# Chunk numbers read in other places, and another order at the end of the first attention of a decoder layer

### What does this kernel compute?

```python
x = x + xattn(layernorm(x), ctx, bias, mask)   # 16 heads, up to 2048 keys a batch, softmax over keys
x = x + attn(layernorm(x))                     # 16 heads, clamped scores, probabilities, values
x = x + ffn(x)                                 # 8 experts, top 32 of 128 rows each, 512 -> 2048 -> 512
```

### What does the change do?

- VectorE reads a chunk's batch once or twice a chunk, behind a block reduction, and uses the register again; before, each use of a running row read it anew.
- In chunk 0 the value evacuation moves between the two halves of the maxima.
- The layer norm's negated mean no longer stands ahead of the variance: both are issued without a wait between them and counted on one semaphore. The reciprocals take three operations, not four.
- In the last two chunks: VectorE adds batch 0's cross projection and takes its statistics around the first half of the last maxima; ScalarE normalises it between the exponentials; TensorE turns it and projects its values between the turned probabilities, and splits cross projection 2 by parts. The value projection of batch 0 moves to the bank of the turned values, which are turned only once it is evacuated.
- Values of chunks move to other slots of `v_s`, as the new values of batches 0 and 1 come earlier. The split of one weight goes in four parts.

```diff
-        TURN_BANKS = [[6, 7, 5, 3], [6, 5, 6, 7], [0, 5, 1, 2], [4] * 4, [7, 2, 3, 1]]
-        V2_BANKS = [3, 0, 1, 4]
+        TURN_BANKS = [[6, 7, 5, 3], [6, 5, 6, 7], [4, 5, 1, 2], [4] * 4, [7, 2, 3, 1]]
+        V2_BANKS = [7, 0, 1, 4]
...
+            turned_last(prev)
             transposed(1, 1)
-            turned_last(prev)
             turned_out(last)
             exponents(last, 0)
             exponents(last, 1)
+            normed_cross(0)
             rescaling(last)
             exponents(last, 2)
+            transposed(2, 0)
+            exponents(last, 3)
             transposed(1, 2)
-            exponents(last, 3)
             turned_second(last)
             turned_last(last)
-            normed_cross(0)
             turned_out(last + 1)
-            transposed(2, 0)
             normed_cross(1)
...
-            def statistics(b, negate=False):
+            def statistics(b):
                 link(v.bn_stats(stats[:, b], x_s[:, b]))
                 link(v.bn_aggr(aggr[:, b], stats[:, b]))
-                if negate:
-                    negated_mean(b)
+                variance_and_mean(b)
+
+            def variance_and_mean(b):
+
                 v.tensor_scalar(rstd[:, b:b + 1], aggr[:, b, 1:2], EPS_LN, None, ALU.add).then_inc(var_ok, 1)
-
-            def negated_mean(b):
-
-                link(v.tensor_scalar(aggr[:, b, 0:1], aggr[:, b, 0:1], -1.0, None, ALU.mult))
+                v.tensor_scalar(aggr[:, b, 0:1], aggr[:, b, 0:1], -1.0, None, ALU.mult).then_inc(var_ok, 1)
...
-                link(v.tensor_scalar(norm_c[:, now], neg_max[:, now], 0.1 * MASKED, None, ALU.is_lt))
-                link(v.tensor_tensor(total[:, now], norm_c[:, now], total[:, now], ALU.mult))
+                link(v.scalar_tensor_tensor(total[:, now], neg_max[:, now], 0.1 * MASKED, total[:, now], ALU.is_lt, ALU.mult))
                 link(v.reciprocal(total[:, now], total[:, now]))
-                ins = v.tensor_tensor(norm_c[:, now], norm_c[:, now], total[:, now], ALU.mult)
+                ins = v.scalar_tensor_tensor(norm_c[:, now], neg_max[:, now], 0.1 * MASKED, total[:, now], ALU.is_lt, ALU.mult)
...
             def odd_chunk(t):
-                nm = running(neg_max, t)
-                maximum(t, nm, 0)
-                maximum(t, nm, 1)
+                block_maxima(t, 0)
+                b = chunk_b(dve, t)
+                nm = running(neg_max, b)
+                negated_maxima(t, nm, 0)
+                block_maxima(t, 1)
+                before = chunk_b(dve, t - 1)
+                negated_maxima(t, nm, 1)
...
-            def even_chunk(t):
-                nm = running(neg_max, t)
-                maximum(t, nm, 0)
+            def even_chunk(t, before):
+                block_maxima(t, 0)
+                b = chunk_b(dve, t)
+                nm = running(neg_max, b)
+                negated_maxima(t, nm, 0)
                 maximum(t, nm, 1)
...
             maximum(0, nm, 0)
+            v_evacuate(0, 0)
             maximum(0, nm, 1)
-            v_evacuate(0, 0)
...
+            dve.wait_ge(biased_ok, B)
+            cross_sum(0)
+            transposed(1, 1)
+            nm = running(neg_max, last_b)
             maximum(last, nm, 0)
+            dve.wait_ge(o_out, 1)
+            statistics(0)
             maximum(last, nm, 1)
             moved_maxima(last, nm)
...
             turned_probs(last, 0)
-            dve.wait_ge(biased_ok, B)
-            cross_sum(0)
-            transposed(1, 2)
+            transposed(2, 0)
+            cross_sum(1)
             dve.wait_ge(pt_mm, 4 * last + 3)
             v.tensor_copy(big_b[:, 2 * KC:3 * KC].rearrange("p h k -> p (h k)"), ps[:, 2]).then_inc(pt_dve, 1)
-            dve.wait_ge(o_out, 1)
-            statistics(0, True)
-            rescale(last, running(state, last))
-            add_sums(last)
-            cross_output(1)
-            transposed(2, 0)
-            add_values(last, last + 1)
+            rescale(last, running(state, last_b))
+            transposed(1, 2)
+            dve.wait_ge(o_out, 2)
+            statistics(1)
+            add_sums(last, running(total, last_b))
+            dve.wait_ge(in_sb, 32)
+            values_out(0)
+            add_values(running(state, last_b), last + 1)
...
             turn_probs(last, 0)
             turn_probs(last, 1)
+            pe.wait_ge(o_out, 1)
+            turn_batch(2, 0)
             cross_terms(1, (3,))
             turn_batch(1, 2)
             turn_probs(last, 2)
+            pe.wait_ge(tr_lo_ok[2], 1)
+            pe.wait_ge(summed, last)
+            values_terms(0, (0,))
+            turn_probs(last, 3)
+            values_terms(0, (1, 2, 3))
             pe.wait_ge(tr_lo_ok[1], 3)
-            pe.wait_ge(o_out, 1)
-            cross_terms(2, (0, 1))
-            turn_probs(last, 3)
+            values(last, 0, at_end=True)
+            cross_terms(2, (0,))
+            pe.wait_ge(v2_out, 1)
+            turn_values(last + 1)
+            cross_terms(2, (1,))
+            turn_batch(2, 1)
             cross_terms(2, (2, 3))
-            values(last, 0, at_end=True)
-            turn_batch(2, 0)
-            turn_values(last + 1)
-            values_project(0)
-            turn_batch(2, 1)
             turn_batch(1, 3)
             values_project(1)
             cross_project(3)
```

More of the change, by code:

```diff
@@ L417, in shifts @@
                 for b in range(B):
-                    pool.wait_ge(var_ok, n * B + b + 1)
+                    pool.wait_ge(var_ok, 2 * (n * B + b) + 1)
                     g.tensor_tensor(rstd[:, b:b + 1], rstd[:, b:b + 1], minus_half[:, b:b + 1], ALU.pow).then_inc(rstd_ok, 1)
                     pool.wait_ge(rstd_ok, n * B + b + 1)
+                    pool.wait_ge(var_ok, 2 * (n * B + b) + 2)
                     g.tensor_tensor(shift[:, b:b + 1], aggr[:, b, 0:1], rstd[:, b:b + 1], ALU.mult).then_inc(shift_ok, 1)
@@ L901, in link @@
                 dve.wait_ge(dchain, links[0])
-            def statistics(b, negate=False):
+            def statistics(b):
                 link(v.bn_stats(stats[:, b], x_s[:, b]))
                 link(v.bn_aggr(aggr[:, b], stats[:, b]))
-                if negate:
-                    negated_mean(b)
+                variance_and_mean(b)
+            def variance_and_mean(b):
                 v.tensor_scalar(rstd[:, b:b + 1], aggr[:, b, 1:2], EPS_LN, None, ALU.add).then_inc(var_ok, 1)
-            def negated_mean(b):
-                link(v.tensor_scalar(aggr[:, b, 0:1], aggr[:, b, 0:1], -1.0, None, ALU.mult))
+                v.tensor_scalar(aggr[:, b, 0:1], aggr[:, b, 0:1], -1.0, None, ALU.mult).then_inc(var_ok, 1)
             def normed_batch(b, done):
                 dve.wait_ge(rstd_ok, b + 1)
+                dve.wait_ge(var_ok, 2 * b + 2)
                 v.tensor_scalar(norm[:, b], x_s[:, b], aggr[:, b, 0:1], rstd[:, b:b + 1],
@@ L941, in _ @@
             dve.wait_ge(in_x[0], 16)
-            statistics(0, True)
+            statistics(0)
             dve.wait_ge(in_x[1], 16)
-            statistics(1, True)
+            statistics(1)
             dve.wait_ge(in_mask, 32)
@@ L948, in _ @@
             dve.wait_ge(in_x[2], 16)
-            statistics(2, True)
+            statistics(2)
             dve.wait_ge(in_x[3], 16)
-            statistics(3, True)
+            statistics(3)
             dve.wait_ge(place_mm, 1)
@@ L978, in v_evacuate @@
                 dve.wait_ge(v_mm, t + 1)
-                v.tensor_tensor(v_s[:, odd].rearrange("p (j g) d -> p j g d", j=STRIPS)[:, :, :, 0:DH],
+                v.tensor_tensor(v_s[:, 2 + odd].rearrange("p (j g) d -> p j g d", j=STRIPS)[:, :, :, 0:DH],
                                 heads((pv, pk)[odd][:]), heads(bv_b[:]), ALU.add).then_inc(v_out, 1)
@@ L1031, in _, with running, block_maxima @@
             prev = chunk_before_last(dve)
-            def running(tensor, t):
-                b = chunk_b(dve, t)
+            def running(tensor, b):
                 return tensor[:, bass.ds(b, 1)].rearrange("p a n -> p (a n)")
-            def maximum(t, nm, half):
+            def block_maxima(t, half):
                 dve.wait_ge(s_mm, t + 2)
@@ L1043, in maximum, with negated_maxima @@
                                 AX.X, ALU.max).then_inc(loop_dve, 1)
+            def negated_maxima(t, nm, half):
+                hs = slice(8 * half, 8 * half + 8)
                 dve.wait_ge(loop_dve, 4 * t + half + 1)
                 v.scalar_tensor_tensor(negm[:, hs], mc[:, hs], -1.0, nm[:, hs], ALU.mult, ALU.min).then_inc(negm_ok, 1)
+            def maximum(t, nm, half):
+                block_maxima(t, half)
+                negated_maxima(t, nm, half)
             def moved_maxima(t, nm):
@@ L1064, in turned_probs, with add_values @@
                 v.tensor_copy(big_b[:, c * KC:(c + 1) * KC].rearrange("p h k -> p (h k)"), ps[:, c]).then_inc(pt_dve, 1)
-            def add_values(t, n):
-                st = running(state, t)
+            def add_values(st, n):
```

(97 more changed lines are left out.)

### Where does the old version spend its time?

How to read it: one execution, slowest core, us unless ns; L and a number is a source line. 1 busy time by engine, 2 the same in 40 slices (tenths; PEclk the granted TensorE clock), 3 DMA queues, 4 the chain that set the end, 5 groups by cost and what they waited for, 6 DMA issues and landing times.

```text
span 446.1 us, 9703 instructions
## 1 busy us (share of the span) xinstructions
PE 431.2 (97%) x3361; PEld 353.4 (79%) x3361; DVE 366.4 (82%) x514; ACT 309.6 (69%) x635; POOL 105.9 (24%) x135
## 2 busy tenths in 40 slices
PE   8999999999998889999999999999999999999995
PEld 3888889898986679877768887878787787878794
DVE  7878878788887876868888998998989898998872
ACT  4746686868676534667376878788877778787852
POOL 7172000000020119100141411505050421405002
PEclk9999999999999999999999999999999999999998
DMA  7990101010006520800000699999999999899002
GB/s 276 378 362 11 49 3 47 0 47 0 0 1 239 187 94 1 282 3 3 1 1 1 237 387 387 387 387 387 387 353 356 313 338 351 306 343 333 19 1 94
DMA packets 43104, 82.04 MB, mean 184 GB/s; under 512 B 2629, under 2 KB 3782, under 8 KB 43078
## 3 DMA queue, kind: packets, MB, share of 16 engines
q1 hardware_dynamic: 41814, 81.09, 51.2%
q10 hardware_dynamic: 1264, 0.59, 0.5%
HBM read 80.57 MB, written 1.10 MB: 183 GB/s over the span
## 4 chain that ended last, share of the span: by engine, by line
PE 87%; DVE 7%; ACT 2%; DMA 2%; issue 1%; DVEq 1%; SPq 1%; ACTq 0%
PE po L1994 19%; PE pk L1994 12%; PE pv L1994 10%; PE ps L1533 4%; PE ps L1617 4%; PE pv L1514 4%; PE pv L1498 3%; PE po L2020 3%; PE pk L1514 3%; PE pv L1533 3%; PE ps L1678 3%; PE pk L1498 3%; PE po L1630 2%; PE ps L1610 2%; PE po L1533 2%; DMA ctx_s<-in_ctx_t 2%
## 5 line engine op out<-in xcount | busy, mean ns | idle before, releaser
L1424 DVE TENSOR_TENSOR w_lo<-att_w,w_hi 128x2048 fp32r<-128x2048 f32 x60 | 137.7, 2306 | 19.3 <-ACT w_hi L835 19.3
L835 ACT CAST w_hi<-att_w 128x2048 fp32r<-128x2048 f32 x60 | 115.3, 1922 | 15.4 <-PE po L1994 15.4
L590 ACT ACTIVATE big_a<-ps,negm 128x128 f32<-128x128 f32 x176 | 62.3, 395 | 4.0 <-DVE negm L1045 3.8
L1994 PE MATMUL po<-w_hi,ht_hi 128*128 128x512 f32 (+1 forms) x128 | 50.0, 391 | 0.0
L1994 PE MATMUL po<-w_hi,ht_lo 128*128 128x512 f32 (+1 forms) x128 | 48.7, 380 | 0.0
L1994 PE MATMUL po<-w_lo,ht_hi 128*128 128x512 f32 (+1 forms) x128 | 48.6, 380 | 0.0
L590 ACT ACTIVATION_READ_ACCUMULATOR big_a<-ps,negm 128x1 f32 x176 | 41.2, 234 | 0.0
L1042 DVE TENSOR_REDUCE mc<-ps 128x8 f32<-128x1024 f32 x22 | 26.9, 1221 | 10.1 <-PE ps L1610 9.4
L558 POOL CAST back_now<-state 128x128 fp32r (+1 forms) x8 | 8.8, 1095 | 94.8 <-PE ps L2039 88.7
L1994 PEld LDWEIGHTS po<-w_hi,ht_lo 128*128 128x128 f32 x128 | 24.0, 188 | 5.0
L1994 PEld LDWEIGHTS po<-w_lo,ht_hi 128*128 128x128 f32 x128 | 24.1, 188 | 4.5
(11 more groups left out here) (427 smaller groups left out, 1087.9 us busy)
## 6 DMA issues: line engine op xcount, KB each, us to landing
att_w<-in_w SPq DMA_DIRECT2D x64, 1024.0 KB, 7.5
ctx_s<-in_ctx_t SPq DMA_DIRECT2D x6, 256.0 KB, 3.3
att_w<-in_ctx_t SPq DMA_DIRECT2D x5, 256.0 KB, 2.6
x_s<-in_x SPq DMA_DIRECT2D x4, 256.0 KB, 3.7
att_w<-in_wk SPq DMA_DIRECT2D x1, 1024.0 KB, 7.1
att_w<-in_wq SPq DMA_DIRECT2D x1, 1024.0 KB, 9.5
att_w<-in_wv SPq DMA_DIRECT2D x1, 1024.0 KB, 12.0
att_w<-in_sv SPq DMA_DIRECT2D x1, 1024.0 KB, 14.8
```

The costliest lines, as they stand in the source:

```text
L590: ins = a.activation(big_a[:, h], ps[:, c, g * P:(g + 1) * P], ACT.Exp, bias=negm[:, h:h + 1], accum_out=sums[:, h:h + 1])
L835: a.copy(w_hi[:, i % SLOTS], att_w[:, i]).then_inc(hi_ok, 1)
L1424: v.tensor_tensor(w_lo[:, i % SLOTS], att_w[:, i], w_hi[:, i % SLOTS], ALU.subtract).then_inc(lo_ok, 1)
L1994: ins = mm(dst, l, r, start=start and i == 0, stop=i == len(terms) - 1, skip_group_check=True)
```

### How fast was the old version?

| what | value |
|---|---|
| time, median of 3 runs (lowest to highest) | 448.43 us (447.4 to 448.69) |
| profiled execution: its own time / span | 447.9 us / 446.1 us |
| TensorE matmul busy | 431.2 us, 97% |
| VectorE busy | 366.4 us, 82% |
| ScalarE busy | 309.6 us, 69% |
| GpSimd busy | 105.9 us, 24% |
| granted TensorE clock, mean | 0.997 |

### What did the forecast say?

The prediction took TensorE to bound the kernel where the change acts. Its terms were the end 3.0, the evacuation ahead of the loop 0.4 and the loop 0.1: 448.4 - 3.0 - 0.4 - 0.1 = 444.9 us, range 442.9 to 447.3.

### Faster or slower?

The kernel now needs 1.1% less time.

| | before | after |
|---|---|---|
| time, median (lowest to highest) | 448.37 us (447.4 to 448.69, 4 runs) | 443.23 us (443.16 to 443.58, 4 runs) |
| ratio, 95% interval | | 0.9887 (0.9875 to 0.9898) |
| profiled execution: its own time / span | 447.9 / 446.1 us | 443.28 / 441.6 us |

What follows compares the result with a forecast made beforehand.

Steps and rivals of the forecast that it cites:

- The loop has no gap, so hidden reads are worth about 0.1 us there: Loop over key chunks: TensorE is busy 20.63 of 20.70 us, so VectorE's savings there give only 0.1 us.
- Hidden reads free sums that TensorE doesn't wait for: Loop: moving reads behind longer reductions hides about 0.65 us each, but TensorE did not wait for the late sums.
- The end is worth 3.0 us, as 1.5 of 4.5 us of gaps stay: End of attention: closing batch 0 earlier fills TensorE's gaps, 4.5 us together; 1.5 us kept, so 3.0 us gained.
- The earlier evacuation in chunk 0 is worth 0.4 us: Ahead of the loop: TensorE waits 0.46 us for the value evacuation, now one reduction earlier; about 0.4 us gained.
- New waits come in, for ScalarE's normalisation among its exponentials and for the bank of the turned values: End of attention: normalisation stands among exponentials, and turning the last values needs the value evacuation first; no separate size given.
- The gain reaches the end: After the end of attention: TensorE runs nearly without gaps into the second attention, so the gain should reach the end.
- The way to slower: the read might wait for the reduction ahead of it: Loop, 10 chunks: negated maxima and exponentials delayed some 0.65 us each, 6.5 us less 3.4 gained: 451.5 us; slower 0.06.

### Why was the prediction right about the gain, and wrong about what made it?

The main cause: in the last two chunks of the first attention TensorE waited 4.37 us, and after the change 0.72 us, with the same 177 matmuls; that stretch went from 21.99 to 17.99 us, 4.00 of the 5.04 us that the traces differ. Two changes share it about equally: a new order of the steps in the three engines' programs, and a shorter chain on VectorE (chunk numbers read behind long operations, and fewer small operations). The length of that stretch, in us:

| VectorE's reads and small operations | old order | new order |
|---|---|---|
| as before | 21.99 | 19.94 |
| as after | 20.23 | 17.99 |

So the order is worth 2.05 or 2.24 us, and the reads with the small operations 1.76 or 1.95. The whole kernel took 446.7 us with the order alone and 445.95 with everything but the order (the gain of chunk 0 is in the latter), beside 448.36 before. Of the second part the reads carry most. With only the chunk-number reads of the last two chunks moved, the stretch became 1.63 us shorter (446.78 us beside 448.51), and with only the small operations saved 0.40 us (448.18 beside 448.51, by the time alone not to be told from no change). With only the evacuation of chunk 0 moved, which touches nothing in that stretch, it repeated to 0.01 us (21.98).

Point by point:

- *The loop has no gap, so hidden reads are worth about 0.1 us there.* Nearly so. The reads are hidden (an addition that began after 0.65 us of idle time now begins at once), and TensorE's window in the middle of the loop is 20.63 of 20.70 us busy as before. Loop and last chunk but one together became 0.35 us shorter; 0.16 of that came with only the last two chunks' reads changed, and as much with only the small operations changed, so not all of it belongs to the loop's reads.
- *Hidden reads free sums that TensorE doesn't wait for.* This is the step that failed. It holds in the loop, from which it was read, but the sum gave the whole gain at the end to the order and gave the reads there no term. There VectorE's chain from the last scores to the division of batch 2 had two exposed reads, 0.64 and 0.65 us, and TensorE's turn of that batch waits for this chain. With these reads moved alone, the stretch became 1.63 us shorter. The rows stood in the trace of before, as idle time ended by "issue", and its chain of work named the reads. With the order alone, one such read was still there (0.67 us) and TensorE stood 1.08 us at the turn.
- *The end is worth 3.0 us, as 1.5 of 4.5 us of gaps stay.* Mis-sized: 4.00 us, and 0.72 us of gaps stayed. The order by itself was over-rated (3.0 forecast, 2.05 measured, or 2.24 on top of the other changes); the reads and small operations, which had no term, made up for it. That the total came so near is in part luck.
- *The earlier evacuation in chunk 0 is worth 0.4 us.* Right cause, size too small: with these two lines alone swapped, the stretch from the scores of chunk 0 to those of chunk 1 went from 13.78 to 13.09 us, 0.69. The idle time of 0.46 us that was taken for the price went, but TensorE's busy time there fell too, from 13.32 to 13.09 us: the ends of matmuls are modelled, so part of a wait can stand as busy. Starts of matmuls would have shown the whole.
- *New waits come in, for ScalarE's normalisation among its exponentials and for the bank of the turned values.* They cost nothing here: TensorE waited 0.4 us for the exponentials, beside 0.9 before, and not at all for the bank. (With the order alone it waited 0.33 us for the evacuation of that bank.)
- *The gain reaches the end.* Right: from the start of the second attention's key projection both kernels take 266.5 us.
- *The way to slower: the read might wait for the reduction ahead of it.* It did not happen. The negated maxima start 1.37 us after their reduction starts, in the last chunk before (138.60 to 139.97 us, with the read ahead of the reduction) and as much in the loop after (84.73 to 86.10, with the read between).

The measured 443.23 us lies 1.7 us under the forecast 444.9: by the three stretches about 1.0 us of that comes from the end, 0.3 from chunk 0 and 0.25 from the loop.

### What carries over to other kernels?

An idle time that no engine ended ("issue") cost nothing in the loop, where another engine was full, nor at one place of the end, and about its whole length where it stood on the chain that this engine waited for (1.46 us were won at two idle times of 0.64 and 0.65): price each place by the stretch it lies in, not by the loop where it is most frequent. A register read was free behind a reduction of 1.2 us, which lasts longer than the read, and can be placed there. Where three programs are woven into one schedule, compare stretches between marks that both kernels have; moving steps on one engine alone can cost more than the whole weave gains (7.45 us here, beside 4.00).

### What did the runs show of the hardware?

In chunk 0, VectorE's operations on 8 or 16 numbers a partition took 0.65, 1.22 and 0.72 us before the change, where the same lines take 0.17 or 0.18 us later, while GpSimd ran four additions of two tensors in a row, about 1.26 us apart (5.03 us for the four, from 30.40 us). By that spacing the additions end at about 31.66, 34.17 and 35.43 us (an estimate), and the three slow operations end at 31.72, 34.22 and 35.46.

```profile
31.07 0.65 DVE L1045 SCALAR_TENSOR_TENSOR negm<-mc,neg_max 128x8 f32<-128x8 f32 x1 [0.16 <-DVE mc L1042]
31.64 1.21 DVE L1042 TENSOR_REDUCE mc<-ps 128x8 f32<-128x1024 f32 x1
33.00 1.22 DVE L1045 SCALAR_TENSOR_TENSOR negm<-mc,neg_max 128x8 f32<-128x8 f32 x1
34.14 0.68 DVE L979 TENSOR_TENSOR v_s<-pv,bv_b 128x512 f32<-128x512 f32 x1
34.74 0.72 DVE L1050 TENSOR_TENSOR mdiff<-negm,neg_max 128x16 f32<-128x16 f32 x1
```

The reduction and the evacuation between them, which read PSUM, keep their usual 1.21 and 0.68 us. The Trainium skill, page "SBUF — State Buffer", section "Who interferes with whom", says that a VectorE instruction with two SBUF inputs contends with a GpSimd instruction that reads SBUF, that the port pair the two engines share is "an exclusive lock", and that the order of issue decides who blocks. The trace agrees in what is slow and when it ends (1.22 us, ending within 0.06 us of an addition's end); no run here moved the additions to test it. The kernel after has the same: there the two `negm` take 0.69 and 0.74 us and `mdiff` 1.22 us.

An exposed read of a chunk number cost VectorE 0.64 to 0.67 us in the rows shown, behind operations of about 0.17 us. Behind operations of 0.68 or 0.69 us it cost nothing in one row of the loop (90.12 us), but at the last addition 0.16 us of idle time (153.76 us). In the trace the read is a TENSOR_LOAD from the table, 0.30 us (298 to 323 ns, 44 of them on VectorE's queue before and 15 after), followed by register operations of mostly 0.19 us. The Trainium skill, page "DMA: Bandwidth & Descriptors", section "Latency and other measured facts", gives a floor of about 600 ns for a `tensor_load`. For this load from SBUF the trace differs, with 0.30 us; only the whole exposed read, with the register operations in it, comes to such a length.
